# A decoder kernel's load order at its start and between two layers: input x, scale rows, position bias and bias rows

## The chip, the cores and the metric

The kernel runs on the 8 cores of one Trainium2 chip. Every core runs the same program on its own element of the batch, with its own copy of the weights, and the cores exchange nothing. The metric is the device time in microseconds (us) of the slowest core, as the median over runs.

## What is computed

Two decoder layers in float32, each of self-attention, cross-attention and a feed-forward part, on x of 128 tokens by 512 features per core. The reference, cut to its frame:

```python
x = x + _L0_attn_ref(_layernorm(x), L0_attn_q_codes, ...)      # weights: int32 codes, (code - 8) * scale
x = x + _L0_xattn_ref(_layernorm(x), ctx_4096, mask, L0_xattn_position_bias, ...)
x = x + _L0_ffn_ref(_layernorm(x), L0_ffn_gate_w, ...)         # 2 of 8 experts
x = x + _L1_attn_ref(_layernorm(x), L1_attn_Wq, ...)           # 32 narrow heads
x = x + _L1_xattn_ref(_layernorm(x), ctx_4096, L1_xattn_Wq, L1_xattn_bq, ..., L1_xattn_bo)
x = x + _L1_ffn_ref(_layernorm(x), L1_ffn_weight, L1_ffn_bias, lora_A, lora_B, lora_start_indices)

def _dequant(codes, scales):                                   # first layer
    w = codes.astype(jnp.float32) - 8.0
    return w * jnp.repeat(scales, GS, axis=0)                  # one scale row for 128 rows of w
score = jnp.einsum('bqhd,bkhd->bhqk', h_q, h_k) + position_bias[None]   # second part
```

## The kernel before

**Blocks.** All weights come as 77 blocks of 1 MB (128 partitions by 4 tiles of 512), loaded by SyncE's queue (SP) in two halves of 512 KB into `weights_raw`, a ring of 5 slots. Block n goes to slot n % 5, so its load waits until block n - 5 has left the slot. Blocks 0 to 17, 19 and 21 belong to the first layer's self-attention (SELFATT): k 0, v 0, q 0, k 1, q 1, v 1, q 2, and then o and q in turn (7 is o 0, 8 is q 3, up to 16, q 7, and 17, o 5), with 19 (o 6) and 21 (o 7) at the end. They hold int32 codes. Blocks 18, 20 and 22 to 52 are those of the cross-attention (CROSS0) but for 50 (k 0 of the last attention); 24 is v 1, 27 v 2. Then come the experts (53, 55), 54, the narrow attention (56, 58), 57 (CROSS1, v 0), the second cross-attention (CROSS1) and the last weight, block 76.

**Codes.** VectorE (DVE) turns each tile of a code block in place into weights (`dequantize`, L1165): (code - 8) times its scale row. A scale row lies in one partition, and has to stand in all 128. TensorE (PE) does that with a product of a one-hot choice and the row (`broadcast_row`, L606) into one of four PSUM banks for the first 28 rows, later of two; a bank is free again once DVE has used the row in it. Row r belongs to tile r % 4 of code block r // 4. From row 26 on, every fourth row is sent to all partitions by a DMA instead (`SPREAD_BY_DMA`, L552), into one of four buffers (`kT_step`, `head_mask` 2, `bias_o`, `bias_ffn`). PE issues rows ahead of its products: `rows_until(n)` says up to which row they have gone out when block n's product ends, and `EARLY_ROWS` sets it for the first blocks; the rows of product n are put between its four tiles. Later the rows go three blocks ahead (`BCAST_AHEAD`). DVE dequantizes in the same order, and does its other work (`rotate`, `row_max`) in between.

**Blocks of floats.** From block 18 on a block is split into a high and a low part for exact products: ScalarE (ACT) copies the high half (L244), GpSimd (POOL) and DVE subtract the low (L252, L260). Each engine runs its own program in order, with waits on semaphores.

**Other loads**, all on SP in program order between the block loads: `ident`, scales (first half of the rows), x; cos and sin; `tables`, nine small ones (L568); `contextT`, `small`; the three `rows` (L577): `bias_o` and `bias_ffn`, 2 KB each, and `starts`, 16 bytes, each sent to 128 partitions; `position_bias`, 256 KB for each of 8 steps, into `head_mask` (three slots, of which the first two hold the raw scales before); `bias_v`, 4 KB sent to 128 partitions. The buffers `bias_o` and `bias_ffn` hold scale rows first, so `rows` wait until all tiles are dequantized.

**Start.** ACT makes the high part of the scales (L1078), then centres x and sums the squares, POOL takes the factor, PE turns the centred x, ACT writes it to `v_step`, and the first product follows.

## Time and profile before

| | us |
|---|---|
| median of 3 runs (414.31 to 418.63) | 414.79 |
| the profiled execution | 413.5 |
| its span on the slowest core, core 5 | 412.0 |
| spans of the other cores | 406.8 to 409.0 |
| PE busy | 371.9 (90%) |
| DVE busy | 300.5 (73%) |
| ACT busy | 238.4 (58%) |
| POOL busy | 145.2 (35%) |
| moved by DMA | 90.49 MB, 220 GB/s in the mean |

Times in the views are microseconds from the start of a core's span. The granted clock of PE is 1.00 on core 5, its full level. "PE", "DVE", "ACT", "POOL" are the four computing engines, "SPq" the instructions of SyncE that issue DMAs. An arrow "<-" in brackets names what ended an engine's idle time, with its length ahead of it.

### The profile page before, as it was taken

What the parts mean: (1) busy time and instruction counts of PE and PEld (TensorE: products, weight loads), DVE (VectorE), ACT (ScalarE), POOL (GpSimd) and SP (SyncE); (2) the same over time, 40 slices, a digit from 0 to 9 for tenths busy, and PEclk for the clock granted to TensorE, in tenths of its full rate; (3) what the DMA queues carried; (4) which work ended last, traced back from release to release, by engine and by line L of the source; (5) the groups of instructions that cost most, each with busy time, mean ns of one, the idle gap of its engine ahead of it and who ended that gap; (6) DMA issues with size and microseconds to landing.
All of it is one profiled execution on the core that took longest, in us unless ns stands there. A gap on an engine that the chain in (4) does not pass through costs nothing.

```text
span 412.0 us, 6481 instructions; the slowest of 8 cores (406.8 to 412.0 us)
## 1 busy us (share of the span) xinstructions
PE 371.9 (90%) x1709; PEld 264.9 (64%) x1709; DVE 300.5 (73%) x441; ACT 238.4 (58%) x541; POOL 145.2 (35%) x111
## 2 busy tenths in 40 slices
PE   2899879999999779999899998897899988999996
PEld 1445535455565557788687887675668666887764
DVE  2678555676475688999999999676796468887743
ACT  4012434444666578878759768556374367888630
POOL 0012110011323344445235258453720186665401
PEclk9999999999999999999999999999999999999999
DMA  7998789886986999999999988842356048880000
GB/s 194 291 270 237 181 269 294 271 251 167 301 188 216 318 337 327 314 338 270 315 290 327 336 270 253 292 156 88 118 100 257 2 129 243 244 281 24 2 0 25
DMA packets 28754, 90.49 MB, mean 220 GB/s; under 512 B 4352, under 2 KB 5120, under 8 KB 28720
## 3 DMA queue, kind: packets, MB, share of 16 engines
q1 hardware_dynamic: 28720, 90.09, 71.4%
q8 instruction: 15, 0.25, 0.2%
q14 instruction: 19, 0.16, 0.1%
HBM read 89.81 MB, written 0.26 MB: 219 GB/s over the span
## 4 chain that ended last, share of the span: by engine, by line
PE 54%; DVE 14%; DMA 14%; issue 8%; SPq 4%; ACT 4%; DVEq 1%; POOL 0%; ACTq 0%; POOLq 0%
DMA weights_raw<-weights_q 11%; PE proj_bank L147 9%; PE y_bank L163 6%; PE y_bank L147 6%; DVE weights_split L260 5%; PE proj_bank L152 5%; PE proj_bank L163 4%; PE score_bank L757 4%; PE y_bank L152 3%; DMA weights_raw<-weights_v 3%; PE outT_bank L779 3%; PE turn_bank L611 3%; PE probsT_bank L611 2%; ACT weights_split L244 2%; SPq L568 2%
## 5 line engine op out<-in xcount | busy, mean ns | idle before, releaser
L252 POOL TENSOR_TENSOR weights_split<-weights_raw,weights_split 128x512 fp32r<-128x512 f32 x82 | 122.8, 1513 | 113.2 <-ACT weights_split L244 113.0
L260 DVE TENSOR_TENSOR weights_split<-weights_raw,weights_split 128x512 fp32r<-128x512 f32 (+1 forms) x89 | 123.4, 1425 | 10.2 <-ACT weights_split L244 8.5
L244 ACT ACTIVATE weights_split<-weights_raw 128x1024 fp32r<-128x1024 f32 x114 | 115.9, 1052 | 22.7 <-PE y_bank L152 8.3
L147 PE MATMUL proj_bank<-weights_split,contextT 128*128 128x512 f32 x160 | 42.8, 406 | 2.0 <-DVE weights_split L260 1.1
L163 PE MATMUL y_bank<-weights_raw,v_step 128*128 128x512 f32 x88 | 43.3, 592 | 0.0
L147 PE MATMUL proj_bank<-weights_split,xT 128*128 128x512 f32 x144 | 37.6, 403 | 4.0 <-ACT xT L948 2.8
L147 PE MATMUL y_bank<-weights_split,outT 128*128 128x512 f32 x144 | 36.9, 398 | 1.1 <-ACT outT L1118 0.6
L1538 POOL TENSOR_TENSOR q_tok<-direct,crossed 128x512 f32<-128x512 f32 x9 | 11.7, 1304 | 72.5 <-DVE crossed L1244 72.0
L147 PEld LDWEIGHTS proj_bank<-weights_split,contextT 128*128 128x128 f32 x160 | 29.1, 188 | 10.4 <-issue 4.7
L978 ACT ACTIVATE probs<-score_bank,neg_max 128x128 f32<-128x128 f32 x74 | 26.1, 367 | 14.8 <-DVE neg_max L1286 14.7
L147 PEld LDWEIGHTS y_bank<-weights_split,outT 128*128 128x128 f32 x144 | 26.6, 188 | 8.4 <-issue 2.3
L147 PEld LDWEIGHTS proj_bank<-weights_split,xT 128*128 128x128 f32 x144 | 25.7, 189 | 9.6 <-issue 5.0
L163 PE MATMUL proj_bank<-weights_raw,v_step 128*128 128x512 f32 x64 | 31.5, 592 | 0.0
L606 PE MATMUL proj_bank<-scales,row_choice 128*128 128x512 f32 x26 | 17.8, 684 | 12.5 <-DVE scales L1402 8.1
L1286 DVE TENSOR_REDUCE neg_max<-score_bank 128x4 f32<-128x512 f32 (+1 forms) x19 | 12.8, 675 | 19.4 <-PE score_bank L757 17.9
L1165 DVE SCALAR_TENSOR_TENSOR weights_raw<-weights_raw,proj_bank 128x512 f32<-128x512 int32 x26 | 17.8, 684 | 12.3 <-DMA weights_raw<-weights_q 8.5
L969 ACT ACTIVATE probsT<-probsT_bank 128x512 f32<-128x512 f32 (+1 forms) x24 | 13.8, 574 | 21.0 <-PE probsT_bank L611 21.0
L163 PEld LDWEIGHTS y_bank<-weights_raw,v_step 128*128 128x128 f32 x88 | 16.1, 190 | 10.3 <-issue 9.3
L978 ACT ACTIVATE probs<-masked_scores,neg_max 128x128 f32<-128x128 f32 x32 | 12.5, 392 | 17.2 <-DVE neg_max L1286 17.2
L1005 ACT ACTIVATE qT<-turn_bank 128x512 f32<-128x512 f32 x17 | 10.1, 592 | 21.3 <-PE turn_bank L611 21.3
L152 PE MATMUL proj_bank<-weights_split,contextT 128*128 128x512 f32 x80 | 22.2, 399 | 0.0
L1165 DVE SCALAR_TENSOR_TENSOR weights_raw<-weights_raw,turn_bank 128x512 f32<-128x512 int32 x27 | 18.4, 682 | 5.1 <-DMA weights_raw<-weights_o 5.0
(226 smaller groups left out, 654.9 us busy)
## 6 DMA issues: line engine op xcount, KB each, us to landing
weights_raw<-weights_q SPq DMA_DIRECT2D x50, 512.0 KB, 8.4
weights_raw<-weights_o SPq DMA_DIRECT2D x50, 512.0 KB, 6.7
weights_raw<-weights_k SPq DMA_DIRECT2D x24, 512.0 KB, 8.4
weights_raw<-weights_v SPq DMA_DIRECT2D x24, 512.0 KB, 9.2
head_mask<-in_position_bias SPq DMA_DIRECT2D x8, 256.0 KB, 8.2
head_mask<-in_scales SPq DMA_DIRECT2D x6, 256.0 KB, 8.3
kT_step<-in_scales SPq DMA_DIRECT2D x4, 256.0 KB, 9.7
weights_raw<-weights_moe_a SPq DMA_DIRECT2D x2, 512.0 KB, 5.0
```

The lines of the kernel that those rows point to most:

```text
L147: pe.matmul(out, stationary(HI, kt), moving(part, kt), start=first and kt == 0 and part == HI, stop=False, skip_group_check=True)
L152: done = pe.matmul(out, stationary(LO, kt), moving(HI, kt), start=False, stop=last and kt == KT - 1, skip_group_check=True)
L163: done = pe.matmul(out, stationary(kt), moving(kt), start=first and kt == 0, stop=last and kt == KT - 1, skip_group_check=True)
L244: act.activation(self.split_tiles(n, HI, half * h, half * (h + 1)), self.raw_tiles(n, half * h, half * (h + 1)), ACT.Copy).then_inc(self.h ...
L252: pool.tensor_tensor(self.split_tiles(n, LO, t, t + 1), self.raw_tiles(n, t, t + 1), as_f32(self.split_tiles(n, HI, t, t + 1)), ALU.subtra ...
L260: dve.tensor_tensor(self.split_tiles(n, LO, a, z), self.raw_tiles(n, a, z), as_f32(self.split_tiles(n, HI, a, z)), ALU.subtract).then_inc( ...
L606: pe.matmul(bcast_bank(r), row_choice[:, row:row + 1].broadcast_to([128, 128]), scales[:, r // SCALE_ROWS, :], start=True, stop=True).then ...
L611: last = pe.transpose(bank[:, h * 128:(h + 1) * 128], tok[:, h * 128:(h + 1) * 128], ident[:])
L757: last = pe.matmul(bank[:, h * 128:(h + 1) * 128], qT[:, h, :], keys, start=not masks, stop=True, skip_group_check=True)
L969: act.activation(probsT[:, cols_of(heads)], turned_probs(layer, s, part)[0][:, cols_of(heads)], ACT.Copy)\
L978: last = act.activation(probs_slot(layer, s)[:, h * S:(h + 1) * S], src[:, h * S:(h + 1) * S], ACT.Exp, bias=neg_max[:, slot(layer, s), h: ...
L1165: dve.scalar_tensor_tensor(raw, raw.bitcast(I32), 8.0, row, ALU.subtract, ALU.mult)\
```

## The change

1. x and the first scales are issued by ACT's queue, x first; SP starts with `ident` and goes straight to block 0. ACT runs a one-element copy first, then centres x, and makes the high part of the scales only after that.
2. `EARLY_ROWS` is 4, 10, 16, 22, 28 for 9, 13, 19, 24: PE issues four scale rows, not nine, ahead of the first product, and the turns of x come before all of them. The rows sent by DMA begin with 30, so row 26 goes by PE (13 DMAs of rows for 14).
3. The position bias of steps 0 and 1 is issued behind blocks 16 and 17, for blocks 19 and 23.
4. `starts` gets a semaphore of its own and is issued behind block 10. `bias_o` and `bias_ffn` are issued behind block 58, `bias_v` behind block 56.

The diff, cut to its core:

```diff
-EARLY_ROWS = [9, 13, 19, 6 * KT]
+EARLY_ROWS = [KT, 10, 16, 22, 28]
...
-        rows = [(bias_o, "bias_o"), (bias_ffn, "bias_ffn"), (starts_i, "starts")]
+        rows = [(bias_o, "bias_o"), (bias_ffn, "bias_ffn")]
...
             sp.dma_start(ident[:], a["ident"]).then_inc(ident_loaded, 16)
-            sp.dma_start(scales_raw[:, 0, :], a["scales0"][0]).then_inc(scales_loaded[0], 16)
-            sp.dma_start(x[:], a["x"]).then_inc(x_loaded, 16)
             load(2)
...
             load(2 * RAW_SLOTS + 1)
+            sp.dma_start(starts_i[:], a["starts"].partition_broadcast(128)).then_inc(starts_loaded, 16)
             sp.dma_start(masked_scores[:], a["contextT"]).then_inc(context_loaded, 16)
...
             for s in range(STEPS):
-                load(NUMBER[CROSS0, "v", s])
-                if s == 1:
-                    sp.wait_ge(stream.dequantized, KT * len(CODE_NUMBER))
-                    for to, name in rows:
-                        sp.dma_start(to[:], a[name].partition_broadcast(128)).then_inc(rows_loaded, 16)
+                load(NUMBER[CROSS0, "v", s] if s >= 2 else NUMBER[SELFATT, "qo"[s], 7 - 2 * s] + 1)
+                if s == 0:
+                    sp.wait_ge(scales_ready, 2)
...
-                if s == 5:
-                    sp.wait_ge(small_ready, 1)
-                    sp.dma_start(bias_v, a["bias_v"].partition_broadcast(128)).then_inc(bias_v_loaded, 16)
+            load(NUMBER[NARROW, "q", 0] + 1)
+            sp.wait_ge(small_ready, 1)
+            sp.dma_start(bias_v, a["bias_v"].partition_broadcast(128)).then_inc(bias_v_loaded, 16)
+            load(NUMBER[CROSS1, "q", 0])
+            for to, name in rows:
+                sp.dma_start(to[:], a[name].partition_broadcast(128)).then_inc(rows_loaded, 16)
...
-            for r in range(KT // 2):
-                broadcast_row(r)
             norm(NORM_OF[SELFATT])
-            for r in range(KT // 2, rows_until(-1)):
+            for r in range(rows_until(-1)):
                 broadcast_row(r)
...
-            scales_high_part(0)
-
+            act.dma_start(x[:], a["x"]).then_inc(x_loaded, 16)
+            act.dma_start(scales_raw[:, 0, :], a["scales0"][0]).then_inc(scales_loaded[0], 16)
+            act.wait_ge(half_set, 1)
+            act.activation(std[:], minus_half[:], ACT.Copy)
...
+            scales_high_part(0)
```

Three places show how instructions move. First ACT's program at the start of the kernel, before (each row is a line, an operation and what it writes and reads; `head_mask` holds the raw scales here):

```order
L1078 ACTIVATE scales<-head_mask 128x512
L1083 ACTIVATE centered,neg_mean<-x_stream 128x512
L1087 ACTIVATE centered<-x_stream,neg_mean 128x256 x2
L1089 ACTIVATE direct,sum_squares<-centered 128x512
L953 ACTIVATE v_step<-turn_bank 128x256
```

and in the changed kernel:

```order
L1079 DMA x_stream<-in_x 128x512
L1080 DMA head_mask<-in_scales 128x512
L1082 ACTIVATE std<-minus_half 128x1
L1084 ACTIVATE centered,neg_mean<-x_stream 128x512
L1088 ACTIVATE centered<-x_stream,neg_mean 128x256 x2
L1077 ACTIVATE scales<-head_mask 128x512
L1091 ACTIVATE direct,sum_squares<-centered 128x512
```

The two DMAs and a tiny copy stand in front, and the scales' high part has moved behind the centring of x. Next PE's program from the turn of the first keys to the end of block 2's product (four rows that write `proj0_bank`), before; rows of L606 are scale rows, here 19 to 23:

```order
L611 MATMUL turn0_bank<-ident,k_tok 128x128 x4
L606 MATMUL probsT_bank<-scales,row_choice 128x512
L163 MATMUL proj0_bank<-weights_raw,v_step 128x512
L606 MATMUL proj1_bank<-scales,row_choice 128x512
L163 MATMUL proj0_bank<-weights_raw,v_step 128x512
L606 MATMUL turn1_bank<-scales,row_choice 128x512
L163 MATMUL proj0_bank<-weights_raw,v_step 128x512
L606 MATMUL outT_bank<-scales,row_choice 128x512
L606 MATMUL probsT_bank<-scales,row_choice 128x512
L163 MATMUL proj0_bank<-weights_raw,v_step 128x512
```

and in the changed kernel, with scale rows 16 to 21:

```order
L612 MATMUL turn0_bank<-ident,k_tok 128x128 x4
L607 MATMUL proj1_bank<-scales,row_choice 128x512
L163 MATMUL proj0_bank<-weights_raw,v_step 128x512
L607 MATMUL turn1_bank<-scales,row_choice 128x512
L607 MATMUL outT_bank<-scales,row_choice 128x512
L163 MATMUL proj0_bank<-weights_raw,v_step 128x512
L607 MATMUL probsT_bank<-scales,row_choice 128x512
L163 MATMUL proj0_bank<-weights_raw,v_step 128x512
L607 MATMUL proj1_bank<-scales,row_choice 128x512
L607 MATMUL turn1_bank<-scales,row_choice 128x512
L163 MATMUL proj0_bank<-weights_raw,v_step 128x512
```

Row 20, which is the first to take the bank of a row of block 4 (`proj1_bank`, of row 16), stood ahead of the second tile and stands ahead of the last. Last SP's program from block 22 to the position bias of step 2, before (`weights_1_v` and the like are CROSS0's blocks):

```order
L231 DMA weights_raw<-weights_1_k 128x1024 x2
L231 DMA weights_raw<-weights_1_q 128x1024 x2
L577 DMA bias_o<-in_bias_o 128x512
L577 DMA bias_ffn<-in_bias_ffn 128x512
L577 DMA starts_i<-in_starts 128x4
L582 DMA head_mask<-in_position_bias 128x512
L231 DMA weights_raw<-weights_1_v 128x1024 x2
L231 DMA weights_raw<-weights_1_q 128x1024 x2
L231 DMA weights_raw<-weights_1_k 128x1024 x2
L582 DMA head_mask<-in_position_bias 128x512
```

and in the changed kernel:

```order
L231 DMA weights_raw<-weights_1_k 128x1024 x2
L231 DMA weights_raw<-weights_1_q 128x1024 x2
L231 DMA weights_raw<-weights_1_v 128x1024 x2
L231 DMA weights_raw<-weights_1_q 128x1024 x2
L231 DMA weights_raw<-weights_1_k 128x1024 x2
L580 DMA head_mask<-in_position_bias 128x512
```

The bias rows, `starts` and one step of position bias have left the place ahead of block 24. The position bias of steps 0 and 1 stands behind blocks 16 and 17 now:

```order
L231 DMA weights_raw<-weights_0_q 128x1024 x2
L580 DMA head_mask<-in_position_bias 128x512
L553 DMA bias_o<-in_scales0 128x512
L231 DMA weights_raw<-weights_0_o 128x1024 x2
L580 DMA head_mask<-in_position_bias 128x512
L231 DMA weights_raw<-weights_1_k 128x1024 x2
```

## Rows read from the trace of the kernel before

**Rows 1.** Span of core 0: microseconds from first to last instruction, granted clock.

```profile
core 0: 406.8 us, clock 0.992
```

**Rows 2.** Timeline, DVE of core 5, ends of self- and cross-attention: start, length, instruction.

```profile
135.13 0.69 DVE L1178 SCALAR_TENSOR_TENSOR x_stream<-y_bank,x_stream 128x512 f32<-128x512 f32 x1 [1.08 <-PE y_bank L163]
...
268.05 0.68 DVE L1178 SCALAR_TENSOR_TENSOR x_stream<-y_bank,x_stream 128x512 f32<-128x512 f32 x1
```

**Rows 3.** The same two instructions on core 0.

```profile
129.05 0.69 DVE L1178 SCALAR_TENSOR_TENSOR x_stream<-y_bank,x_stream 128x512 f32<-128x512 f32 x1 [1.08 <-PE y_bank L163]
...
262.80 0.68 DVE L1178 SCALAR_TENSOR_TENSOR x_stream<-y_bank,x_stream 128x512 f32<-128x512 f32 x1
```

**Rows 4.** Chain that ended last, core 5, 0 to 78: start, length, what.

```profile
8.51 17.66 DMA weights_raw<-weights_q
...
26.73 0.70 DVE weights_raw L1165
...
30.21 0.23 PE probsT_bank L606
30.44 0.87 PE proj_bank L163 x2
...
31.37 0.33 SPq L231
...
32.45 1.70 SPq L568
...
41.04 5.19 DMA weights_raw<-weights_q
```

**Rows 5.** Timeline, SP of core 5, the start.

```profile
1.50 0.42 SPq L557 DMA_DIRECT2D head_mask<-in_scales  x1
1.97 0.42 SPq L558 DMA_DIRECT2D x_stream<-in_x  x1
```

**Rows 6.** Stretches of core 0: us; busy PE, PEld, DVE, ACT, POOL; clock; DMA share; GB/s.

```profile
28.00:32.00 4.00, 4.00 (x13) 2.23 (x12) 3.47 (x7) 0.11 (x1) 0.00 (x0) 1.00 0.97 232
32.00:36.00 4.00, 3.49 (x13) 1.65 (x11) 3.07 (x7) 0.60 (x1) 1.27 (x1) 1.00 1.02 350
116.00:120.00 4.00, 4.00 (x18) 2.66 (x17) 3.39 (x6) 2.73 (x11) 0.00 (x0) 1.00 0.96 376
120.00:128.00 8.00, 8.00 (x27) 4.59 (x26) 3.52 (x4) 4.98 (x6) 3.41 (x2) 1.00 1.02 151
```

**Rows 7.** The same of core 5, four stretches.

```profile
74.00:120.00 46.00, 46.00 (x173) 26.03 (x173) 30.41 (x53) 22.70 (x66) 7.90 (x6) 1.00 0.82 233
128.00:134.00 6.00, 6.00 (x20) 3.59 (x19) 3.21 (x3) 4.38 (x5) 3.33 (x2) 1.00 0.48 133
134.00:150.00 16.00, 11.60 (x52) 8.18 (x50) 12.56 (x23) 8.62 (x13) 5.98 (x6) 1.00 1.01 332
150.00:262.00 112.00, 104.81 (x551) 86.01 (x552) 105.58 (x126) 87.83 (x159) 52.42 (x33) 1.00 0.95 306
```

**Rows 8.** Timeline, SP of core 5, end of self-attention.

```profile
124.67 0.33 SPq L577 DMA_DIRECT2D bias_o<-in_bias_o  x1
...
128.01 3.11 SPq L231 DMA_DIRECT2D weights_raw<-weights_v  x2
```

**Rows 9.** Timeline, ACT of core 5, at the norm ahead of cross-attention.

```profile
138.34 1.06 ACT L244 ACTIVATE weights_split<-weights_raw 128x1024 fp32r<-128x1024 f32 x1 [5.07 <-DMA weights_raw<-weights_v]
...
140.80 0.61 ACT L948 ACTIVATE xT<-turn_bank,ln_weight 128x128 fp32r<-128x128 f32 x2
...
149.60 1.06 ACT L244 ACTIVATE weights_split<-weights_raw 128x1024 fp32r<-128x1024 f32 x1 [1.64 <-DMA weights_raw<-weights_v]
```

**Rows 10.** Timeline, PE of core 5, the turns of that norm.

```profile
137.89 0.38 PE L634 MATMUL score_bank<-ident,centered 128*128 128x128 f32 x2
```

**Rows 11.** Timeline of core 5 behind cross-attention, SP's row of block 57, and ACT's.

```profile
250.33 0.33 SPq L231 DMA_DIRECT2D weights_raw<-weights_v  x1
...
270.81 1.99 ACT L244 ACTIVATE weights_split<-weights_raw 128x1024 fp32r<-128x1024 f32 x2
```

More of the change, by code:

```diff
@@ L427, in decoder @@
         scales_loaded = [sem(f"scales_loaded{i}") for i in range(2)]
-        rope_loaded, tables_loaded, rows_loaded = sem("rope_loaded"), sem("tables_loaded"), sem("rows_loaded")
+        rope_loaded, tables_loaded, rows_loaded = sem("rope_loaded"), sem("tables_loaded"), sem("bias_rows_loaded")
+        starts_loaded = sem("starts_loaded")
         small_loaded, causal_loaded, bias_v_loaded = sem("small_loaded"), sem("causal_loaded"), sem("bias_v_loaded")
@@ L1379, in choose_adapter @@
             def choose_adapter():
-                dve.wait_ge(rows_loaded, 16 * len(rows))
+                dve.wait_ge(starts_loaded, 16)
                 chain(dve.tensor_copy(starts_f[:], starts_i[:]), adapter_step)
```

## The prediction, made before the changed kernel ran

> **What bounds the kernel now.** I read the spans of the cores first: core 5 ends last at 412.0 us (the table), core 0 first at 406.8 [rows 1]. Then the timeline of DVE, for the instruction that adds a layer part's output to x, on both. Self-attention ends at 135.13 on core 5 and at 129.05 on core 0, cross-attention at 268.05 and 262.80 [rows 2, 3]. What is left is 412.0 - 268.05 = 143.95 us on core 5 and 144.0 on core 0: the same. So the difference is made before 268, and only the stretches before it matter for this change.
>
> Third, the chain of core 5's first 78 us [rows 4]. It is made of DMA and of SP: block 4 is issued at 8.51 and its first half lands 17.66 later, at 26.17. DVE dequantizes its first tile, row 20 gets the bank, and block 2's product ends at 30.44 + 0.87 = 31.31. That frees the slot for block 7 (31.37). Then SP issues nine tables from 32.45 on, and block 8 goes out only at 41.04, 9.67 us behind block 7, and is waited for. Fourth, the stretches. From 74 to 120 PE is busy all 46.00 us and DMA 0.82 of the time: there PE bounds. From 128 to 134 DMA stands at 0.48 and 133 GB/s, and from 134 to 150 at 1.01 and 332, while PE has 11.60 of 16 us [rows 7]. From 150 to 262 DVE is busy 105.58 of 112 us: there DVE bounds, and what comes early at 150 stays early.
>
> **The start.** SP issued scales and x at 1.50 and 1.97, 0.47 apart [rows 5]. Both leave its queue, so every block goes out 2 x 0.47 = 0.94 us earlier; the bytes are the same, so I take 0.9 for block 4's landing (bounds 0 and 0.94). The larger term is the order of the scale rows. Row 20 waits for the bank of row 16, thus for block 4. Before, 3 tiles of the product and rows 20 to 23 stood behind it: from its landing to the product's end, 31.31 - 26.17 = 5.14 us. Now rows 20 and 21 and one tile do. Row 21 waits for the second tile of block 4: DVE began the first at 26.73, at 0.70 each it is through with two by 28.13 [rows 4]. A row (0.23) and a tile (0.87) make 29.23, and 0.3 on top are hand-overs such as stand in the chain twice. So with block 4 where it was, the product ends between 29.2 and 29.5, 1.8 to 2.1 us earlier. With the 0.9, and some hand-over in DVE's 0.70, I take 3.0 us (bounds 1.8 and 3.0). Block 7, the tables and block 8 move by as much; 41.04 becomes 38.0.
>
> What of that arrives at 135? Core 0 was never starved by SP; its DMA runs at a share of 0.97 to 1.02 [rows 6], and it can only gain what DMA gains. There a row sent to 128 partitions is dear: 28 to 32, behind such a row, moves 232 GB/s at 0.97, the next four us 350 at 1.02. Four us short of 118 GB/s are 0.47 MB, or 1.3 us, on top of the row's own 0.26 MB (0.75 us). So row 26, which no longer goes by DMA, gives 2 us of DMA ahead of block 6. `starts`, now behind block 10, takes something back; nothing shows it alone. Its 2 KB cost nothing by bytes, and no more than a third of the 6 us below: 0 to 2, of which I charge 0.8, since blocks 11 and 12 are asked for within 10 us of issue here. Net, self-attention ends 3.0 - 0.8 = 2.2 us earlier on core 5 (bounds 0 and 6.1, the second being core 0's lead).
>
> The Trainium skill, DMA: Bandwidth & Descriptors, section "Issuing engines are not separate DMA queues", says that DMAs of all issuing engines run on the same 16 DMA engines and that a second issuer only saves issue time. By that rule the queue change alone is worth those 0.94 us, and the whole start no more if the row order did nothing; this is the first rival below.
>
> The early ACT copy takes the table load off the path to x. It gives ACT no gain that reaches block 4; worth 0. The scales' high part now waits for x to be centred: about 2 us of ACT ahead of the first scale row, covered by blocks 0 to 4 being on their way until 26.17.
>
> **The end of self-attention.** On core 0, 116 to 120 moves 376 GB/s; 120 to 128, with `bias_o`, `bias_ffn` and `starts` in the queue, 151 at a share of 1.02 [rows 6]. Eight us short of some 350 are 1.6 MB, 4.5 us, and 0.53 MB of their own make 1.5: 6 us of DMA for the three. On core 5 they are issued from 124.67 on, block 24 at 128.01, and its second half's issue is stuck (3.11 us for two) [rows 8]. Block 24 lands at 138.3 and, the second half, just before 139.84; ACT had waited 5.07 us for it, and copies the turned x only behind it, at 140.80 [rows 9]. PE had turned x by 137.89 + 0.38 = 138.27 [rows 10]. Without the three loads and one step of position bias, block 24 (1 MB at 332 GB/s [rows 7] is 3.2 us) lands at about 133. Then ACT waits for the turns alone: 138.3 for 140.80, **2.5 us** (bounds 0 and 2.5). DVE is full from there on, so it is kept. Block 27's wait, 1.64 us at 149.60 [rows 9], and smaller ones behind it shrink too; DVE's idle time in 150 to 262 is only 112 - 105.6 = 6.4, and I take 1.0 of it (bounds 0 and 2.8).
>
> The position bias of steps 0 and 1 now goes out behind blocks 16 and 17, where DMA has 0.18 of 46 us free, 8 us [rows 7], for 0.5 MB (1.6 us): covered, and up to 1.6 if it were not. `bias_v` leaves the middle of cross-attention (0.5 MB, within the 1.0) and goes with the bias rows to blocks 56 to 58. Block 57 was issued at 250.33 and is split at 270.81 [rows 11]: 20 us, of which a landing takes 8 to 10, and 10 to 12 are cover for `bias_v` and the rest. Cost 0.
>
> **Sum**, against the profiled execution's 413.5 (span 412.0 and 1.5 around it): -2.2 - 2.5 - 1.0 = -5.7, 407.8. The profiled execution lies 1.3 under the median of 414.79, and the other cores are 3 us and more ahead of core 5 already, so it stays the one that counts or falls in with them. I split the 1.3 with the roundings and forecast a median of **408.0 us**.
>
> **Rivals.**
> 1. The early gain is used up in the DMA-bound stretch to 75 us: blocks 9 to 12 land no earlier, since all 1 MB blocks are as many as before. For it: core 0's full DMA share. Against it: core 5's at 128 to 134 and the SP pieces of its chain. Left are 2.5 and some 0.5: 413.5 - 3.0 = 410.5, median some 411.
> 2. All comes through: core 5 catches up with core 0's 129.05 (6.1 us), then 2.5 and 1.0: 413.5 - 9.6 = 403.9. Against it: cross-attention took core 0 133.75 us and core 5 132.92 [rows 2, 3], so who comes early waits.
> 3. No change: DVE in cross-attention has a slower pace when its blocks come early, since DVE and POOL get into each other's way. Core 0 came 6.08 earlier at 129.05 and only 5.25 at 262.80; of 5.7 such a loss takes a seventh, and to take all it would need another mechanism. 414.
> 4. Slower: `bias_v` and the bias rows, 1.05 MB sent to 128 partitions, slow blocks 57 to 60. By core 0's price (6 us for half of the bytes) they take some 12 us of DMA, and the cover of block 57 is 10 to 12. It decides when they take over 16, 5.7 beyond a cover of 10; at 20 us the time is 413.5 - 5.7 + 10 = 417.8.
>
> **How the numbers follow.** The forecast 0.58, rival 1 0.19, rival 2 0.10, rival 3 0.10, rival 4 0.03. The range takes the forecast's own bounds (404 to 411) and rivals 1 and 2: 403 to 412.5, leaving out most of rivals 3 and 4. About 1% (4.1 us) is what a measurement of this kernel can tell from no change. Faster by over 1%, under 410.6: 0.58 x 0.95 + 0.10 + 0.19 x 0.45 = 0.74; within 1% 0.23; slower 0.03.
>
> **What would show it.** Right: block 7 issued near 28.4 and block 8 near 38; no issue of over 1 us at block 24, which lands before PE's turns end; ACT's x copies right behind the turns, 3.1 us after the end of self-attention; 144 us from the end of cross-attention. Wrong at the start if block 7 is early but the end of self-attention isn't (rival 1). Wrong in cross-attention if x comes early and the next add comes 132 us or more behind self-attention's. Rival 4 shows as ACT waiting for DMA behind 262.

## The result, and the profile after

| | before | changed |
|---|---|---|
| median, 17 runs each on one chip | 416.21 us | 414.59 us (forecast 408.0) |
| ratio, 95% interval | | 0.9929 [0.9901, 0.9957] |
| profiled execution, its span | 413.5, 412.0 (core 5) | 413.4, 411.1 (core 6) |

The change brings 3.0 us (0.0071 x 416.21) of the 6.8 that were forecast. Eight of the 17 runs of the changed kernel fell into a slower state of the chip, which lifts its median; the others have a median of 413.18, and the ratio, like all that is said of runs below, leaves such runs out. The 414.79 from which I had reckoned was the median of the first three of the 17 runs of the kernel before. The run that was profiled took 413.5, 2.7 less than the median of all 17: I had read an execution that was early by about as much as the change brings. Ratios are compared from here on.

The spans of the cores in the trace of after, for [rows 1]:

```profile
core 0: 408.4 us, clock 0.985
...
core 5: 405.2 us, clock 0.996
core 6: 411.1 us, clock 0.992
```

The ends of self- and cross-attention, DVE of core 6 (start, length, instruction), for [rows 2]:

```profile
134.55 0.69 DVE L1180 SCALAR_TENSOR_TENSOR x_stream<-y_bank,x_stream 128x512 f32<-128x512 f32 x1 [1.09 <-PE y_bank L163]
...
267.36 0.68 DVE L1180 SCALAR_TENSOR_TENSOR x_stream<-y_bank,x_stream 128x512 f32<-128x512 f32 x1
```

Self-attention ends at 134.55 on the slowest core, for 135.13 before. Core 5, the slowest before at 412.0, is now the fastest at 405.2.

The start, SP of core 6: block 7, the first and last table, block 8, for [rows 4].

```profile
29.76 1.11 SPq L231 DMA_DIRECT2D weights_raw<-weights_o  x2
30.92 0.77 SPq L567 DMA_DIRECT2D ln_weight<-in_ln_weight  x1
...
35.79 0.42 SPq L567 DMA_DIRECT2D batch_number<-in_batch_number  x1
...
36.78 1.88 SPq L231 DMA_DIRECT2D weights_raw<-weights_q  x2
```

Block 7 is 1.6 us earlier than core 5's 31.37 and not 3.0 (0.5 in the mean of the cores, table below). ACT and PE of core 6 show why:

```profile
1.06 0.41 ACTq L1079 DMA_DIRECT2D x_stream<-in_x  x1
1.50 0.45 ACTq L1080 DMA_DIRECT2D head_mask<-in_scales  x1
...
5.01 0.63 ACT L1084 ACTIVATE centered<-x_stream 128x512 f32<-128x512 f32 x1 [1.47 <-DMA x_stream<-in_x]
...
9.40 0.63 ACT L1077 ACTIVATE scales<-head_mask 128x512 fp32r<-128x512 f32 x1 [2.67 <-DMA head_mask<-in_scales]
```

```profile
10.97 0.77 PE L607 MATMUL proj_bank<-scales,row_choice 128*128 128x512 f32 x1 [3.40 <-DVE scales L1404]
```

The scales, issued behind x while SP sends the first blocks, are still waited for at 9.40, and PE stands idle for them.

At the norm ahead of cross-attention (ACT of core 6) the turned x is copied 3.02 us behind 134.55, ended by PE's turns and not by block 24, for [rows 9]:

```profile
137.57 0.63 ACT L947 ACTIVATE xT<-turn_bank,ln_weight 128x128 fp32r<-128x128 f32 x2 [0.78 <-PE turn_bank L635]
```

Stretches of core 6 (columns as in [rows 6]), for [rows 7]:

```profile
74.00:120.00 46.00, 45.25 (x170) 25.64 (x169) 28.64 (x50) 22.83 (x66) 8.13 (x7) 0.99 0.79 219
128.00:134.00 6.00, 6.00 (x22) 3.73 (x20) 3.25 (x3) 4.95 (x6) 3.90 (x2) 1.00 0.65 186
...
150.00:262.00 112.00, 105.45 (x556) 86.38 (x555) 106.58 (x126) 86.00 (x158) 50.43 (x32) 1.00 0.97 297
```

Behind cross-attention there are 411.1 - 267.36 = 143.7 us (143.95 before): `bias_v` and the bias rows cost nothing there.

### The profile page after: what moved, and what is told of

It is laid out like the page before. It is cut to its first block, busy times and chain, and to the rows that moved or that the text cites. A ratio compares the mean times of both kernels' runs of the same rounds, so it can differ in the third digit from the quotient of the medians.

```text
span 411.1 us, 6484 instructions; the slowest of 8 cores (405.2 to 411.1 us)
## 1 busy us (share of the span) xinstructions
PE 374.4 (91%) x1710; PEld 267.7 (65%) x1710; DVE 303.1 (74%) x441; ACT 239.1 (58%) x542; POOL 144.2 (35%) x111
## 4 chain that ended last, share of the span: by engine, by line
PE 59%; DVE 17%; DMA 9%; issue 9%; ACT 4%; DVEq 1%; ACTq 0%; POOL 0%; SPq 0%; POOLq 0%
PE proj_bank L147 9%; PE y_bank L163 8%; DVE weights_split L260 7%; PE y_bank L147 6%; PE proj_bank L163 5%; PE proj_bank L152 5%; PE score_bank L758 4%; PE y_bank L152 3%; PE turn_bank L612 3%; PE outT_bank L780 3%; DMA weights_raw<-weights_q 3%; PE probsT_bank L612 3%; DMA weights_raw<-weights_o 2%; ACT weights_split L244 2%; DMA weights_raw<-weights_k 2%
## 5 line engine op out<-in xcount | busy, mean ns | idle before, releaser
L147 PE MATMUL proj_bank<-weights_split,contextT 128*128 128x512 f32 x160 | 43.3, 410 | 3.6 <-DVE weights_split L260 2.7
L163 PE MATMUL y_bank<-weights_raw,v_step 128*128 128x512 f32 x88 | 45.2, 613 | 0.0
L977 ACT ACTIVATE probs<-score_bank,neg_max 128x128 f32<-128x128 f32 x74 | 26.2, 368 | 13.6 <-DVE neg_max L1288 13.5
L1288 DVE TENSOR_REDUCE neg_max<-score_bank 128x4 f32<-128x512 f32 (+1 forms) x19 | 12.8, 674 | 22.6 <-PE score_bank L758 21.0
L152 PE MATMUL proj_bank<-weights_split,contextT 128*128 128x512 f32 x80 | 23.0, 411 | 0.0
L612 PEld LDWEIGHTS probsT_bank<-ident,probs 128*128 128x128 f32 x104 | 12.1, 141 | 14.3 <-issue 13.6
```

The lines of the kernel that those rows point to most:

```text
L147: pe.matmul(out, stationary(HI, kt), moving(part, kt), start=first and kt == 0 and part == HI, stop=False, skip_group_check=True)
L152: done = pe.matmul(out, stationary(LO, kt), moving(HI, kt), start=False, stop=last and kt == KT - 1, skip_group_check=True)
L163: done = pe.matmul(out, stationary(kt), moving(kt), start=first and kt == 0, stop=last and kt == KT - 1, skip_group_check=True)
L612: last = pe.transpose(bank[:, h * 128:(h + 1) * 128], tok[:, h * 128:(h + 1) * 128], ident[:])
L977: last = act.activation(probs_slot(layer, s)[:, h * S:(h + 1) * S], src[:, h * S:(h + 1) * S], ACT.Exp, bias=neg_max[:, slot(layer, s), h: ...
L1288: dve.tensor_reduce(neg_max[:, slot(layer, s), some], scores, AX.X, ALU.max, negate=True).then_inc(maxed, 1)
```

## The experiments

Each trace gives eight cores. The table has their means; the ratio is against the kernel before on the same chip, with its 95% interval. "7" is the issue of block 7, "SA" the end of self-attention, "xT" the copy of the turned x behind it, "cross" the length from SA to the end of cross-attention.

| kernel | chip | ratio | 7 | SA | xT | cross |
|---|---|---|---|---|---|---|
| before, first trace | | | 30.57 | 131.92 | 4.76 | 132.36 |
| changed, first trace | | 0.9929 | 30.03 | 131.97 | 3.01 | 132.37 |
| e1_scales_sp | A | 0.9890 [0.9853, 0.9927] | 28.19 | 131.38 | 3.01 | 132.78 |
| e2_start_alone | A | 0.9957 [0.9929, 0.9986] | 30.62 | 132.57 | 5.37 | 133.56 |
| e3_bias_alone | A | 0.9982 [0.9951, 1.0013] | 31.69 | 134.60 | 3.04 | 133.05 |
| e4_rows_alone | A | 0.9982 [0.9948, 1.0016] | 29.36 | 132.93 | 5.55 | 135.77 |
| c1_before | B | | 31.30 | 133.67 | 6.07 | 134.53 |
| c2_after | B | 0.9905 [0.9877, 0.9933] | 30.63 | 133.12 | 3.01 | 132.58 |
| e5_rows_and_bias | B | 0.9916 [0.9886, 0.9946] | 29.34 | 132.61 | 3.01 | 132.76 |
| e6_no_row_by_dma | B | 0.9994 [0.9961, 1.0026] | 30.02 | 135.22 | 3.02 | 133.86 |
| f1_before_no_pool | C | 1.0036 [1.0000, 1.0072] | 32.15 | 134.96 | 4.36 | 133.32 |
| f2_after_no_pool | C | 0.9792 [0.9732, 0.9853] | 29.80 | 133.53 | 3.01 | 129.22 |
| f3_big_rows_late | C | 0.9951 [0.9913, 0.9989] | 33.23 | 135.08 | 3.01 | 132.22 |
| f4_after_starts_late | C | 0.9900 [0.9854, 0.9945] | 29.94 | 131.24 | 3.02 | 132.99 |
| g1_scales_sp_no_pool | D | 0.9790 [0.9738, 0.9843] | 29.08 | 131.60 | 3.01 | 128.15 |
| g2_after_no_pool_again | D | 0.9806 [0.9759, 0.9853] | 29.77 | 131.63 | 3.01 | 127.90 |
| g3_bias_alone_no_pool | D | 0.9849 [0.9775, 0.9923] | 31.73 | 133.71 | 3.01 | 128.39 |

SA scatters over the cores of one trace (127.53 to 137.71 in c2, a standard deviation of some 3 us), so a mean of eight is good to about 1 us and a difference of two such means to about 1.5. Block 7's means are good to 0.2 to 0.5. Those of "cross" are good to 0.5 to 0.9 in the kernel before, since its cores differ, and mostly to 0.2 in the changed one.

A sharper measure of the small effects is in the runs themselves, for each lists the spans of its eight cores. Their mean moves by about 1 us from run to run, so the average over all runs of a kernel is good to 0.2 to 0.5, and a difference of two to about 0.5. Against the kernel before on the same chip, in us: e1 -3.1, e2 -0.2, e3 -0.6, e4 +0.1; c2 -3.3, e5 -2.7, e6 +0.5; f1 +0.1, f2 -7.1, f3 -1.5, f4 -3.5; g1 -8.0, g2 -7.2, g3 -4.8; and for the two kernels at the end of this part, h1 -1.3, h2 -1.6. Below this is called the mean span. The time itself goes by the slowest core.

**The scales on SP's queue again (e1).**

```diff
+            sp.dma_start(scales_raw[:, 0, :], a["scales0"][0])   # behind ident
-            act.dma_start(scales_raw[:, 0, :], a["scales0"][0])
+            scales_high_part(0)          # ahead of the wait for x, not behind centring
```

> The changed kernel, but the scales go on SP's queue again, behind ident and ahead of block 0, their high part is ACT's first conversion and the first two scale rows stand ahead of the norm on PE; x stays on ACT's queue. Theory (the scales land late): in the changed kernel ACT waited 2.67 us for the scales and the first scale row came at 10.97 instead of 8.10; here the high part starts before 7.6, the first row is at about 8.1, the first dequantization at about 9, and block 7 goes out near 28.5 instead of 29.4 to 31.1. If the time of a start is kept to the end, the time is some 1.5 to 2 us under the changed kernel's, ratio to before 0.988 to 0.990. Rival (the first blocks' landing sets the start anyway): block 7 stays at 29.4 to 31 though the first row is early, ratio as the changed kernel's, 0.993.

Block 7 comes at 28.19, and the trace (core 6, ACT and PE) has the scales and the first row four us earlier than above:

```profile
5.36 0.63 ACT L1080 ACTIVATE scales<-head_mask 128x512 fp32r<-128x512 f32 x1 [2.30 <-DMA head_mask<-in_scales]
```

```profile
6.92 0.77 PE L608 MATMUL proj_bank<-scales,row_choice 128*128 128x512 f32 x1 [6.92 <-DVE scales L1406]
```

So the late scales are shown as the cause of the missing microseconds at block 7. The time, though, is at most a little better (0.9890 beside 0.9905 and 0.9929 on other chips), and the mean span falls no further than with the change as it was (-3.1 and -3.3).

**The parts alone (e2, e3, e4).** e2 is the change without its SP part from block 10 on, e3 that part alone, and e4 this line alone:

```diff
-EARLY_ROWS = [9, 13, 19, 6 * KT]
+EARLY_ROWS = [KT, 10, 16, 22, 28]
```

> The kernel before with the first part of the change alone: x and scales on ACT's queue, the new early rows, PE's rows behind the norm; starts, bias rows, bias_v and position bias where they were. Theory (what the start wins by its order is lost by the late scales): block 7 within 0.6 us of before's, end of self-attention as before in the mean of the cores (132 us), turned x copied 3 to 7 us behind it as before, ratio 0.998 to 1.002. Rival (my prediction's start term holds and the lost part is elsewhere): 2 us faster, ratio 0.995.

> The kernel before with the second part alone: starts behind block 10, position bias of steps 0 and 1 behind blocks 16 and 17, bias_v and bias rows late; the start as before. Theory (all of the measured gain comes from the end of self-attention): turned x copied 3.0 us behind the end of self-attention on all cores, ratio 0.991 to 0.995. Rival (the gain is made by the start, and this part gives its own back in cross-attention): turned x at 3.0 us too, but cross-attention longer by as much, ratio 0.998 to 1.002.

> The kernel before with the new numbers of early scale rows alone (row 26 by PE instead of by DMA among it). Theory (the row order is good for 2 us as long as the scales are early): block 7 goes out near 28.5 instead of 29.9 to 31.4, the end of self-attention comes 1 to 2 us earlier in the mean of the cores; of the time about 1 us, ratio 0.996 to 0.998. Rival (the DMA-bound stretch up to 75 us takes it back): block 7 earlier, end of self-attention at 132 in the mean, ratio 1.000.

e2 is 0.4% faster, near its rival's 0.995, though its mean span is only 0.2 us lower. e3 removes the wait at the turned x on every core (3.0 us behind SA, 3.2 on one of them), as its theory said, but measures 0.9982, the rival's figure; its cross-attention is not longer than e2's or e4's on this chip, so the rival's reason does not hold. e4 has block 7 at 29.36 and nothing of it in the time. None of the three carries the gain by itself, and on this same chip the whole change with early scales (e1) takes 3.1 us off the mean span where e2 and e3 together take 0.9.

The first traces show why the start needs the other part. In the kernel before, the core that came first to SA (core 4, 127.96) took longest in cross-attention, 135.12, and one of the last (core 2, 134.68) took the least, 129.90: what came early waited. In the changed kernel every core takes 132.05 to 132.80 behind an SA of 129.42 to 134.55, so there an earlier SA is kept. This is read from the traces; g2 and g3 below test it.

**Both kernels on one chip, and the queue taken out (c1, c2, e5).** c1 and c2 are the two kernels unchanged; e5 is e3 and e4 together, with x and scales where they were.

> The kernel before, unchanged, for a trace from the same chip as the next three. Theory (the chip makes part of the difference between traces, and the stages of one trace each were compared too closely): end of self-attention between 132 and 135 in the mean of the cores, turned x 4 to 6 us behind it, cross-attention 132 to 136 us. Rival: it repeats the first trace of before within 0.3 us in each of these means (131.9, 4.8 and 132.4).

> The changed kernel, unchanged, beside the kernel before on this chip. Theory (both parts of the change are needed together): ratio 0.989 to 0.994, block 7 near 30, turned x 3.0 us behind the end of self-attention. Rival (the parts add up: 0.9957 and 0.9982 measured alone): 0.994.

> The kernel before with the new numbers of early rows and the whole second part (starts, position bias, bias_v, bias rows); x and scales stay first on SP's queue, ACT and PE begin as before. Theory (the queue change gives nothing, since what it takes from SP it puts on the landing of the scales): ratio as the changed kernel's or up to 0.003 lower, block 7 at 28.5 to 29.5. Rival (SP's queue, 0.94 us shorter, is what counts): 0.002 to 0.004 higher than the changed kernel's.

The kernel before does not repeat its first trace: SA is 1.8 us later in the mean, the wait ahead of the turned x 1.3 longer, cross-attention 2.2 longer, and core 0, the fastest at 406.8 in [rows 1], takes 415.4. Against this trace the change shows -0.55 us at SA, within the scatter, and -1.95 in cross-attention. The first pair of traces had shown +0.05 and +0.01, with an execution of the kernel before that was 2.7 us under its median; c1 and c2 both lie 1.3 above the medians of their kernels on chip B, so this pair is the better matched. e5 does as well as the whole change (0.9916 and 0.9905, mean span -2.7 and -3.3), so x and scales on ACT's queue are worth nothing that can be measured; block 7 is 1.3 us earlier without it. From c1 to e5 the early start seems to fade: -1.96 us at block 7, -1.52 at block 8 (39.22 to 37.70), -1.02 at block 10 (48.11 to 47.09), -1.06 at SA; only the first of these is clear of the scatter.

**No scale row by DMA (e6).**

```diff
-SPREAD_BY_DMA = [r for r in range(EARLY_ROWS[-1], KT * len(CODE_NUMBER)) if r % KT == 2]
+SPREAD_BY_DMA = []
```

> The changed kernel with no scale row by DMA: rows 30, 34 and so on (17 rows of 0.26 MB written to 128 partitions) go by PE as the others do. Theory (from block 7 to 75 us DMA is the limit, and that is where an earlier start is lost): block 10 goes out 2 us or more earlier than in the changed kernel, the end of self-attention comes 3 us or more earlier, ratio 0.983 to 0.988. Rival (PE and DVE limit there, DMA is only busy): block 10 no earlier, 17 rows of 0.23 us on PE and their waits for a bank make self-attention 3 us longer, ratio 0.996 to 1.004.

The rival wins. Stretches of core 6, first of c2, then of e6:

```profile
35.00:50.00 15.00, 14.33 (x63) 8.66 (x61) 10.41 (x19) 6.29 (x18) 2.55 (x2) 1.00 0.98 227
50.00:75.00 25.00, 24.31 (x88) 13.53 (x87) 16.54 (x30) 11.06 (x39) 2.55 (x2) 1.00 0.98 296
```

```profile
35.00:50.00 15.00, 14.48 (x59) 8.73 (x60) 10.26 (x19) 6.13 (x19) 2.56 (x2) 1.00 0.80 200
50.00:75.00 25.00, 24.44 (x90) 13.65 (x88) 15.96 (x28) 10.35 (x36) 2.55 (x2) 1.00 0.71 216
```

The DMA share falls from 0.98 to 0.71 and PE stays as full. There are 13 such rows in the changed kernel, not the 17 of the expectation (rows 30, 34 and so on to 78). Up to 120 us DMA is busy 93.1 us in the mean of the cores instead of 107.8, so a row takes about 1.1 us of DMA. Over self-attention PE is busy 122.4 us in the mean instead of 119.2 and idle 12.8 instead of 13.9: 3.2 us more work, 1.1 less waiting (within the scatter), SA 2.1 later. Self-attention is a sum of PE's work and some 13 us of PE's idle time, of which 8.9 lie in the first 10 us.

**POOL's tile in cross-attention (f1, f2).** The same edit in the kernel before and in the changed one:

```diff
-    return 1 if ORDER[n][0] == CROSS0 else 2
+    return 0 if ORDER[n][0] == CROSS0 else 2
```

> The kernel before with no tile of a cross-attention block split by POOL: DVE does the low parts of all four tiles, and POOL no longer works beside it there. Theory (what the bias part wins in DVE's idle time it loses again to DVE and POOL getting into each other's way): the 128x1024 splits take 1.2 us as the five did that stood alone (6.88 us), instead of 1.54; 63 of them are 77 us for the 81.5 of now, so cross-attention is 3 to 5 us shorter than the kernel before's 134.5, ratio 0.988 to 0.993. Rival (POOL's tile is real help): DVE is 29 x 0.53 = 15 us longer and cross-attention 10 us or more, ratio 1.025.

> The changed kernel with the same edit: POOL splits nothing in cross-attention. Theory: cross-attention 127 to 129 us instead of 132.6, and the change is worth more without POOL than with it, since DVE's busy time is then the same with and without the change: 3.5 to 4.5 us of cross-attention instead of 1.95; ratio to before 0.976 to 0.981. Rival (the pace of DVE has nothing to do with POOL; the gain of the change stays 2 us in cross-attention): 2 us apart from the kernel before with the same edit.

Stretches from SA to the end of cross-attention, one core each of c1, c2, f1 and f2 in this order; the third "(x" is DVE:

```profile
132.09:265.19 133.10, 122.48 (x631) 99.86 (x630) 121.50 (x150) 99.60 (x176) 59.86 (x40) 0.99 0.98 305
```

```profile
131.80:264.03 132.23, 122.54 (x631) 99.42 (x630) 123.20 (x150) 97.88 (x175) 61.39 (x40) 0.99 0.95 284
```

```profile
135.18:268.51 133.33, 122.47 (x631) 100.14 (x630) 118.13 (x150) 100.98 (x176) 17.56 (x12) 0.99 0.98 303
```

```profile
136.27:263.35 127.08, 120.60 (x631) 98.79 (x630) 117.69 (x150) 99.48 (x175) 17.58 (x12) 1.00 1.00 301
```

The same 150 DVE instructions take 120.96 us in c1 (mean of cores), 123.12 in c2, 118.21 in f1 and 117.59 in f2. DVE's idle time, the length less this, is 13.6, 9.5, 15.1 and 11.6. With POOL beside it the change takes 4.1 us from DVE's idle time and hands 2.2 back as slower DVE instructions; without POOL nothing is handed back (118.21 and 117.59), and cross-attention shrinks by 4.1. In time the change is worth 0.9792 / 1.0036 = 0.976 without POOL's tiles and 0.9905 with them. f1's own expectation fell: DVE is 2.7 us faster there, but idle 1.5 us longer, and the time is no better. What holds it back is in the change, for f2 differs from it by that alone and has the shorter idle time too; g3 below shows that it is the loads. In the first pair of traces the same is seen, only that all is handed back: DVE's time goes from 121.02 to 123.29 us and its idle time from 11.34 to 9.08. POOL's tiles are worth taking away only once those loads are gone.

**Which loads (f3, f4).** f3 is the kernel before with `bias_o`, `bias_ffn` and `bias_v` sent late and nothing else; f4 is the changed kernel with this:

```diff
-            sp.dma_start(starts_i[:], a["starts"].partition_broadcast(128))   # behind block 10
+                    sp.dma_start(starts_i[:], a["starts"].partition_broadcast(128))   # behind the last scale row
```

> The kernel before with the three large broadcast loads alone moved: bias_v behind block 56 or so, the two bias rows behind it; starts and all position bias stay where they were. Theory (these loads are the whole gain of the end of self-attention, and starts behind block 10 and the early position bias cost something before it, since the second part alone measured only 0.9982): turned x 3.0 to 3.5 us behind the end of self-attention, ratio 0.992 to 0.995. Rival (the second part alone gives little because the old start keeps PE waiting for blocks whatever moves behind it): 0.997 to 1.000.

> The changed kernel with starts sent where the position bias of step 2 goes, behind the last scale row, instead of behind block 10. Theory (a load sent to 128 partitions is dear in the stretch that DMA limits, up to 75 us): end of self-attention 0.5 to 1.5 us earlier than in the changed kernel, ratio 0.987 to 0.990. Rival (2 KB are nothing there): ratio as the changed kernel's, 0.990 to 0.993; and if starts was what held the turned x back before, that comes 4 us or more behind the end of self-attention again.

f3: xT at 3.01, ratio 0.9951. The three large rows alone end the wait at the norm; `starts`, left in its old place, does not bring it back. f4 measures what the whole change does (0.9900, 0.9905), so `starts` behind block 10 costs nothing that can be seen; mean spans of -3.5 and -3.3 would not show less than half a microsecond. Whether e3 is really worse than f3 (0.9982 and 0.9951, mean spans -0.6 and -1.5, on two chips) is not settled.

**The start once cross-attention can follow (g1, g2, g3).** The edit of f1 in e1, in the changed kernel, and in e3.

> The changed kernel with scales first on SP's queue, their high part first on ACT, two scale rows ahead of the norm on PE, and no tile of a cross-attention block split by POOL. Theory (self-attention is bound by PE's work and by DMA waits, so an earlier first row is mostly given back by 75 us): block 7 at 28.5, 1.3 us or more ahead of the next kernel's, end of self-attention 0.5 us earlier, cross-attention 129 us as there; time within 0.002 of it, ratio 0.974 to 0.980. Rival (the early scales pay now that cross-attention follows): 1.3 us or more faster than the next kernel, 0.003 or more lower.

> The changed kernel without POOL's tiles in cross-attention, a repetition with more rounds. Theory: ratio 0.975 to 0.981 again, cross-attention 129 us, DVE busy 117.7 of them. Rival (the few runs had it too low; without POOL it is as good as the changed kernel): 0.987 to 0.991.

> The kernel before with the second part alone (starts, position bias, bias_v, bias rows) and no POOL tile in cross-attention. Theory (all that is gained in cross-attention comes from DMA that is free of the broadcast loads there): cross-attention 129 us as with the whole change, ratio within 0.003 of the kernel with the whole change and no POOL tile. Rival (the parts work only together, as 0.9957 and 0.9982 against 0.9905 suggested): ratio 0.990 or more.

g2 repeats f2 (0.9806, 0.9792). g3 has the short cross-attention too (128.39), so that comes from the moved loads. The start part is then the 2.1 us by which g2's SA is earlier, 0.4% in the ratio. The intervals of the ratios overlap, but the mean spans, -7.2 and -4.8, are 2.4 us apart, well clear of the scatter: with the loads moved the start is kept, as the first traces suggested, while e4 alone gave +0.1. g1 is about as good as g2 (mean span 0.8 lower): early scales pay little or nothing more. g1 and g2 took 408.5 and 408.4 us where the kernel before took 416.63, the fastest kernels of this study, 2% under before.

**POOL behind cross-attention (h1, h2).** g1 with one POOL tile, then none, for each block behind it.

```diff
-    return 0 if ORDER[n][0] == CROSS0 else 2
+    return 0 if ORDER[n][0] == CROSS0 else 1     # h2: 0
```

> The changed kernel with scales first on SP's queue, no POOL tile in cross-attention, and one POOL tile in place of two for each block behind it. Theory (what DVE loses beside POOL in the short chains of the last parts counts; DVE has room there, 55 of 77 us busy from 316 to 393): the rest behind cross-attention is 1 to 2 us shorter than 142.6 to 143.6, ratio 0.972 to 0.978. Rival (PE bounds there, 73 of 77 us, and neither DVE nor POOL counts): the rest within 0.5 us, ratio 0.979 as with two tiles.

> The same with no POOL tile anywhere. Theory: DVE takes the first half of every block as one 128x1024 split of 1.22 us, some 27 of them in 130 us, 33 us more for DVE at 85 of 130 busy: it comes near to full, and the rest is 1 us shorter to 3 us longer. Rival (POOL's two tiles are wholly hidden and their removal costs): the rest 5 us or more longer, ratio 0.990 or more.

Both ran on a fifth chip: ratios 0.9974 [0.9941, 1.0007] and 0.9989 [0.9950, 1.0029], some 2% above g1. Neither expectation of h1 holds, and of h2 the rival's does. In h2 what follows cross-attention takes 149.5 us in the mean of the cores, in g1 143.2. There POOL's tiles are needed.

## Why the prediction was wrong, step by step

**What bounds.** That 144 us follow cross-attention and nothing is lost there held: 143.7. The reading of core 5 against core 0 did not. I took 135.13 and 129.05 for properties of these cores and put the sum against the one. In the second trace of before core 0 takes 415.4 and is third from the last; after the change core 5 is the fastest. In 28 runs of the kernel before on chip A core 0 takes 411.8 us in the mean and core 5 412.0, core 5 anything from 404.3 to 418.0, and each of the eight cores is the slowest of some run. One trace of eight cores gives the mechanism, but not a 6 us lead to be won.

**The start: two steps failed.** The first is "covered by blocks 0 to 4 being on their way until 26.17". The scales' high part is not only 2 us later on ACT, its data lands late behind x. In the mean of the cores it begins at 10.01 in c2 for 6.87 in c1, and PE is idle 8.91 of the first 10 us for 8.49. Block 7 gained 0.67 us of the 3.0 forecast; without the queue change (e5) 1.96, close to the lower bound of 1.8, and with early scales and x on ACT's queue (e1, another chip) it goes out 1.2 us earlier still.

But e1 mends this step, and the mean span does not move, so the second counts for more: that the end of self-attention moves with block 7 less 0.8. I had followed a chain through DMA and SP and counted PE's wait at one block. PE's idle time in c1 is 8.5 us up to 10, 1.3 from 10 to 20, 0.5 from 20 to 35, 3.4 from 35 to 75, and none from 75 to 125. An earlier block 7 could take only from the 3.9 between 20 and 75, and took nothing: 4.1 in e5 and 4.0 in e1, with block 7 2.0 and 3.1 us earlier. PE has 119 to 120 us of work up to SA in either order. That is rival 1's outcome, an early gain used up by 75 us. Its reason, that DMA limits the stretch, is at best a part of it: in e6, with a quarter less DMA from 50 to 75, PE's idle time from 20 to 75 falls from 3.2 us (c2) to 1.6, and SA comes no earlier, as PE has more work. What the rest of that idle time waits for is not settled, and neither is how the start gives g2 its 2.1 us at SA over g3: 0.6 of them are idle time, 1.5 are PE's busy time.

Of the smaller terms, the 2 us of DMA for row 26 were 1.1 (e6), of which PE's waiting shows next to nothing, and `starts` at 0.8 is not seen (f4), though f4 could hardly show it.

**The end of self-attention.** The mechanism is shown: no stuck issue at block 24, x copied 3.0 us behind SA on all cores, and f3 pins it on the three large rows. The size came from the slowest core alone: three of the eight cores of that trace had no such wait (xT at 3.0 to 3.1), and the mean fell by 1.75 (4.76 to 3.01), in the second pair by 3.06. The failed step is "DVE is full from there on, so it is kept". The two terms were 2.5 + 1.0; c1 to c2 gave 1.95, the first pair nothing. DVE's idle time did shrink, by 4.1 (2.3 in the first pair), and its busy time grew by 2.2 (2.3). I had seen this as rival 3 and let it take a seventh; in the second pair it takes half and in the first all, and f1 and f2 show that POOL's tile is the cause.

**The moves at no cost** (position bias behind blocks 16 and 17, `bias_v` and bias rows behind 56 to 58) held, so rival 4 did not come. Rival 2 asked for a lead that was no core's own.

**The queue change.** I had counted 0.94 us for it. As made, with the scales behind x and their high part later, it costs block 7 1.3 us (c2 against e5); with the scales left on SP's queue and x alone on ACT's (e1) block 7 is 1.2 us earlier than in e5, on another chip. Neither shows in the time. The Trainium skill, DMA: Bandwidth & Descriptors, section "Issuing engines are not separate DMA queues", says that a second issuer saves only the time of issuing. The runs agree as far as they go: it brought the time nothing that can be measured.

**The sum.** -2.2 - 2.5 - 1.0 was forecast; at the end of cross-attention c1 and c2 are 268.20 and 265.70, -2.5: -0.55 and -1.95. The terms were added up as if each held alone. The mean spans show that they don't: the start gives 0.2 us or nothing without the moved loads (e2, e4) and 2.1 to 2.4 with them (e5 against e3, on two chips; g2 against g3, on one).

## What to carry to other kernels

When work is reordered on an engine that is busy nearly throughout, count its idle time up to the end of the stage before and after, not the distance along one chain: unless its work shrinks too, only idle time can be won. The busy time of DVE isn't a constant where POOL works beside it, so "DVE is full, what comes early stays early" needs the instruction times at the other pace. And read the spread of the cores, and a second trace, before a gap between two cores is put into a sum; what two engines cost each other is worth testing again after each change to the loads, as f1 (nothing) and f2 (1.1% below c2's ratio) show.

## What the runs showed of the hardware

DVE and POOL hold each other up for most of an instruction. In the changed kernel (c2, core 5; DVE, then POOL) one DVE instruction of two tensor operands takes 1.75 us:

```profile
139.33 1.75 DVE L1230 SCALAR_TENSOR_TENSOR x_stream<-centered,rstd,x_stream 128x512 f32<-128x512 f32 x1 [0.25 <-POOL rstd L1551]
```

```profile
139.23 1.30 POOL L252 TENSOR_TENSOR weights_split<-weights_raw,weights_split 128x512 fp32r<-128x512 f32 x1
```

and in c1, with no POOL tile beside it, 0.74:

```profile
145.04 0.74 DVE L1228 SCALAR_TENSOR_TENSOR x_stream<-centered,rstd,x_stream 128x512 f32<-128x512 f32 x1
```

POOL's tile began 0.10 us earlier and ended at 140.53; the rest of it and the instruction's own time make 1.94, 0.2 more than the 1.75. On all eight cores of c2 this instruction takes 1.70 to 1.77 us. In f2, the same kernel without the tile, it takes 0.75 on all eight, here on core 5:

```profile
138.09 0.75 DVE L1230 SCALAR_TENSOR_TENSOR x_stream<-centered,rstd,x_stream 128x512 f32<-128x512 f32 x1 [0.26 <-POOL rstd L1551]
```

The other way round it is POOL that is late: its next tile in c2, begun 0.08 us behind a subtraction of DVE, takes 1.76 us for the 1.30 of the one above.

```profile
141.25 2.92 DVE L260 TENSOR_TENSOR weights_split<-weights_raw,weights_split 128x512 fp32r<-128x512 f32 x2 [0.17 <-ACT weights_split L244]
...
141.33 1.76 POOL L252 TENSOR_TENSOR weights_split<-weights_raw,weights_split 128x512 fp32r<-128x512 f32 x1 [0.80 <-ACT weights_split L244]
```

The Trainium skill, SBUF — State Buffer, section "SBUF: two separate sides", says that DVE and GpSimd have one pair of ports in common, and that between a DVE instruction with two inputs in SBUF and a GpSimd instruction that reads SBUF the first to start holds it to its end, while the other stands. The traces agree in order and, within 0.2 us, in size. It fits with this that moving a block by a microsecond changes DVE's pace, as it decides which instruction meets which tile: the instruction above is slow on three of eight cores in the first trace of before, on none in c1, and on all eight in both traces of the changed kernel. In the part behind cross-attention even 128x8 elements wait, in the changed kernel (core 5) 1.32 us, with a POOL tile begun at 270.37, and 0.29 in e1:

```profile
270.38 1.32 DVE L1459 TENSOR_SCALAR share<-key,best_key,best 128x8 f32<-128x8 f32 x1
```

```profile
271.91 0.29 DVE L1461 TENSOR_SCALAR share<-key,best_key,best 128x8 f32<-128x8 f32 x1
```

Seven of the eight cores of c2 have 1.32 to 1.37 us here, and all eight of e1 0.29. From one add to x to the next it is 17.28 us on core 5 of c2, 16.30 on core 5 of e1, and 16.0 on all eight cores of h2, where POOL has no tile. This one instruction is not the whole difference: the core of c2 that has 0.29 still takes 17.92.
